# Values of attention without the per-head product: the query matrix is folded into the output projection

## What was changed

The V groups are gone from PE, and their read-out from ACT. `place_v` copies from `x_tok`, the normalised tokens, and so SP's load of the next tokens now also waits for the four copies. The query matrices, in a second layout `w_fold` (16 more small loads), are multiplied once into the output projection: two matmuls into `acc[1]` after the prologue. The split of that matrix into two fp16 halves reads PSUM, and DVE takes its maximum and minimum there (used in the check of the last batch in place of a third square on POOL). With V out of the table, `schedule` spreads what is left over the same 64 steps.

```diff
-FC, Y, PROJ, XT, Q, C, V = "fc", "y", "proj", "xt", "q", "c", "v"
-COST = {FC: 1.28, Y: 5.12, PROJ: 1.28, XT: 0.5, Q: 0.64, C: 0.43, V: 0.64}
+FC, Y, PROJ, XT, Q, C = "fc", "y", "proj", "xt", "q", "c"
+COST = {FC: 1.28, Y: 5.12, PROJ: 1.28, XT: 0.5, Q: 0.64, C: 0.43}
...
-PREP = [(XT, k) for k in range(4)] + [(Q, k) for k in range(4)] + [(C, k) for k in range(2)] \
-    + [(V, k) for k in range(4)]
+PREP = [(XT, k) for k in range(4)] + [(Q, k) for k in range(4)] + [(C, k) for k in range(2)]
...
-            sp.wait_ge(w_set, 1)
+            sp.wait_ge(w_set, 2)
...
+            for h in range(H):
+                p = STRIP * (h % G) + DH * (h // G % 2)
+                sp.dma_start(w_fold[p:p + DH, h // 8, p:p + DH], wq_e[h, :, :]).then_inc(fold_in, 16)
...
                     wait_apart(sp, s.pe_done[XT], b * 4)
-                    if exact:
-                        wait(sp, s.q_out, b * 32)
+                    wait_apart(sp, s.vones_set, b * 4)
                     sp.dma_start(x_tok[:, :, :], x_v[b, :, :, :]).then_inc(s.x_in, 16)
...
-                    for t in range(2):
-                        for chunk in range(KD):
-                            tokens = slice((2 * k + t) * P, (2 * k + t + 1) * P)
-                            ins = product(bank[:, t * D + chunk * P:t * D + (chunk + 1) * P],
-                                          lambda x: xn_t16[:, x, chunk, tokens], lambda x: w_q16[:, x, chunk, :])
-                    return ins
...
+                for chunk in range(KD):
+                    ins = nc.tensor.matmul(acc[1][:, chunk * D:(chunk + 1) * D], w_fold[:, chunk, :], wp_stage[:, chunk, :],
+                                           start=True, stop=True)
+                ins.then_inc(folded, 1)
...
-                    elif kind == V:
-                        wait(act, s.vones_set, b * 4)
-                        act.wait_ge(s.pe_done[V], b * 4 + (k + 1))
-                        nc.scalar.activation(v_stage[:, 2 * k:2 * k + 2, :], bank[:, :].rearrange("p (t d) -> p t d", t=2),
-                                             ACT.Copy, scale=1.0 if exact else 1.0 / (XS * WS)).then_inc(s.v_staged, 1)
...
+                def split_fold():
+                    split_lo(w_p16, fold_bank, wp_split)
+                    nc.vector.tensor_reduce(fold_range[:, 0:1], fold_bank, AX.XY, ALU.max).then_inc(used_set, 1)
+                    nc.vector.tensor_reduce(fold_range[:, 1:2], fold_bank, AX.XY, ALU.min).then_inc(wp_split, 1)
...
-                    wait_apart(pool, s.v_staged, b * 4 + 4)
+                    wait_apart(pool, s.xn_set, b * 8 + 8)
                     at = 16 * (g % 2)
                     nc.gpsimd.tensor_copy(v_ones[:, :, G * g:G * g + G, at:at + DH],
-                                          v_stage[:, :, G * g * DH:(G * g + G) * DH].rearrange("p t (h e) -> p t h e", h=G)).then_inc(s.vones_set, 1)
+                                          x_tok[:, :, G * g * DH:(G * g + G) * DH].rearrange("p t (h e) -> p t h e", h=G)).then_inc(s.vones_set, 1)
...
-                        if (kind, k) == (V, 3):
-                            tasks += [(max(done[n] + 1, TT * (NG + g + 1) + ROUND - 1), 1, place_v, (b + 1, g)) for g in range(NG)]
                     if not last:
                         tasks.append((20, 0, inv_std, (b + 1,)))
+                        tasks += [(TT * (NG + g + 1) + ROUND - 1, 1, place_v, (b + 1, g)) for g in range(NG)]
```

More of the change, by code:

```diff
@@ L223, in build @@
         c_row = sb("c_row", [H, N], FP16)
-        v_stage = sb("v_stage", [P, TT, D], FP32)
+        q_store = sb("q_store", [P, TT, D], FP32)
         v_ones = sb("v_ones", [P, TT, H, STRIP], FP32)
@@ L255, in build @@
         used_all = x_tok[0:1, 0, 0:P]
[L258 removed]
+        q_own = q_store[:, :, :].rearrange("p t d -> p (t d)").rearrange("p (k n) -> p k n", k=KD)
         q_rows = [stack[:, :, :].bitcast(FP32) for stack in (key_stack, query_stack)]
@@ L271, in build @@
         wp_stage = s_b[:, :].rearrange("p (g d) -> p g d", g=NG // 2)
-        fc_rows, proj_again = x_tok, v_stage
+        fc_rows, proj_again = x_tok, q_store
+        fold_bank = acc[1][:, :].rearrange("p (g d) -> p g d", g=NG // 2)
         row_norms = var_eps
-        wp_again = q_lo[:, 0, :].bitcast(FP32)
+        fold_range = sb("fold_range", [P, 2], FP32)
         wq_squares = q_hi[:, 0, 0:2 * KD * P].bitcast(FP32)
@@ L418, in run @@
                     load_x(0)
-                    for dst, src in ((w_fc[:, :, :], wfc_t), (w_proj[:, :, :], wproj_t), (w_p[:, :, :], wp_s)):
+                    for dst, src in ((w_fc[:, :, :], wfc_t), (w_proj[:, :, :], wproj_t), (wp_stage, wp_s)):
                         sp.dma_start(dst, src).then_inc(w_again, 16)
@@ L498, in aux_part @@
                         wait(pe, *before)
-                    if not exact and kind in (FC, Y, PROJ, Q, V):
+                    if not exact and kind in (FC, Y, PROJ, Q):
                         ins = paired(b, kind, k, part, bank)
@@ L535, in aux_part @@
                                                    start=chunk == 0, stop=chunk == KD - 1)
[L536 to L541, removed]
                     if part == PARTS[kind] - 1:
@@ L549, in pv @@
                         wait(pe, s.acct_set, b * 8 + (unit - 1))
+                        if not exact and unit == 1:
+                            pe.wait_ge(wp_split, 3)
                         if half == 0:
@@ L614, in body @@
                     steps, _ = schedule(groups)
-                    order = ([(0, V, 2), (0, V, 3)] if first else [(b - 1, Y, 2), (b - 1, Y, 3)]) \
+                    order = ([(0, kind, k) for kind, k in prep_groups(exact)[-2:]] if first else [(b - 1, Y, 2), (b - 1, Y, 3)]) \
                         + [(b + offset, kind, k) for offset, kind, k in groups]
@@ L680, in run @@
                 for n, (kind, k) in enumerate(prep_groups(exact)):
-                    if (kind, k) == (V, 0) and not exact:
-                        act.wait_ge(fc_staged, 16)
-                        nc.scalar.activation(w_fc16[:, 0, :, :], fc_stage, ACT.Copy, scale=WS).then_inc(fc_split, 1)
-                    if kind in (XT, V):
+                    if kind == XT:
                         evac(0, kind, k, aux[n % 2])
+                if not exact:
+                    act.wait_ge(fc_staged, 16)
+                    nc.scalar.activation(w_fc16[:, 0, :, :], fc_stage, ACT.Copy, scale=WS).then_inc(fc_split, 1)
+                else:
+                    act.wait_ge(folded, 2)
+                    nc.scalar.activation(w_p[:, :, :], fold_bank, ACT.Copy).then_inc(fold_again, 1)
                 def split_proj():
@@ L756, in q_split @@
                     if exact:
+                        wait(dve, s.q_out, b * 32)
                         nc.vector.tensor_scalar(q_own[:, chunk, cols], bank[:, :], 1.0, None, ALU.mult).then_inc(s.qlo_set, 1)
@@ L967, in body @@
                         tasks.append((2, -1, split_lo, (w_proj16, proj_stage, proj_split)))
-                        tasks.append((2, 0, split_lo, (w_p16, wp_stage, wp_split)))
+                        tasks.append((2, 0, split_fold, ()))
                     for unit in range(UNITS - 1):
```

55 lines of the change are left out of this document (28 added, 27 removed).

## What the kernel has to compute

```python
xn = _layernorm(x)                                   # x: (16, 1024, 256)
xh = xn.reshape(B, N, 16, 16)
q = einsum('bnhd,hed->bnhe', xh, Wq)                 # one 16x16 matrix per head
scores = einsum('bnhe,bmhe->bhnm', q, q) / NORM      # NORM = 16 ** -0.5
attn = softmax(scores, axis=-1)
res = einsum('bhnm,bmhe->bnhe', attn, q)             # q is the value too
s = res.reshape(B, N, 256) @ Wp.T + bp
h = square(relu(xn @ W_fc.T))                        # 1024 wide
y = h @ W_proj.T                                     # then 5 steps of a spiking unit
out = x + s * silu(spike_rate(y))
```

## The kernel as it stood

| | |
|---|---|
| median of 3 runs | 2662.93 us (2661.62 to 2669.45) |
| profiled execution | 2663.11 us |
| its span in the profile | 2658.1 us |
| PE busy | 2491.2 us, 94% |
| ACT busy | 2111.4 us, 79% |
| DVE busy | 1391.3 us, 52% |
| POOL busy | 728.0 us, 27% |
| granted PE clock, mean | 0.988 |

### Its profile

How to read it: one execution, slowest core, us unless ns; L and a number is a source line. 1 busy time by engine, 2 the same in 40 slices (tenths; PEclk the granted TensorE clock), 3 DMA queues, 4 the chain that set the end, 5 groups by cost and what they waited for, 6 DMA issues and landing times.

```text
span 2658.1 us, 55164 instructions
## 1 busy us (share of the span) xinstructions
PE 2491.2 (94%) x18944; PEld 966.0 (36%) x18944; DVE 1391.3 (52%) x2453; ACT 2111.4 (79%) x2309; POOL 728.0 (27%) x682
## 2 busy tenths in 40 slices
PE   5999999999999999999999999999999999999997
PEld 2333333333333333333333333333333333333333
DVE  5545645456454555545455464554645645456463
ACT  3888888788887878878878887878887888788885
POOL 3313323133231332312222232331313323033240
PEclk8999999999999999999999999999999999999998
DMA  3021020211202012030110302102021020211200
GB/s 119 25 69 45 24 83 8 75 40 37 77 1 86 28 45 69 1 97 17 57 57 10 89 17 66 48 17 82 17 69 45 29 85 1 77 38 39 95 1 26
DMA packets 61079, 127.05 MB, mean 48 GB/s; under 512 B 15378, under 2 KB 16659, under 8 KB 58387
## 3 DMA queue, kind: packets, MB, share of 16 engines
q1 hardware_dynamic: 60818, 123.50, 15.0%
HBM read 89.36 MB, written 34.08 MB: 46 GB/s over the span
## 4 chain that ended last, share of the span: by engine, by line
PE 80%; issue 5%; ACT 5%; DVE 3%; ACTq 0%; DVEq 0%
PE acc L555 34%; PE aux L459 26%; PE scores L581 19%; ACT e L713 4%; PE aux L534 1%; DVE h_t L801 0%; DVE r L795 0%; DVE xn_t L782 0%; DVE q_hi L761 0%; DVE q_lo L763 0%; ACT v_stage L665 0%; PE aux L524 0%; ACT xn_t L658 0%; DVE cnt L811 0%; ACTq L292 0%
## 5 line engine op out<-in xcount | busy, mean ns | idle before, releaser
L713 ACT ACTIVATE e<-scores 128x1024 f32<-128x1024 f32 x2048 | 1985.8, 1022 | 497.2 <-PE scores L581 493.5
L555 PE MATMUL acc<-e,v_ones 128*32 128x512 f32 x8192 | 997.1, 605 | 0.2
L581 PE MATMUL scores<-query_stack,key_stack 49*128 49x512 f16 x4096 | 639.7, 384 | 55.0 <-issue 30.9
L1021 POOL TENSOR_TENSOR r_squared<-r 128x512 f32<-128x512 f32 x256 | 266.6, 1041 | 801.6 <-DVE r L795 788.6
L581 PEld LDWEIGHTS scores<-query_stack,key_stack 49*128 49x128 f16 x4096 | 168.8, 93 | 699.0 <-ACT e L713 544.8
L555 PEld LDWEIGHTS acc<-e,v_ones 128*32 128x32 f32 x8192 | 215.3, 109 | 481.3 <-issue 479.0
L459 PE MATMUL aux<-w_proj,h_t 128*128 128x256 f16 x3072 | 374.5, 273 | 12.6 <-ACT v_stage L665 12.6
L459 PE MATMUL aux<-xn_t,w_fc 128*128 128x512 f16 x1536 | 372.6, 382 | 2.2 <-DVE h_t L801 2.2
L459 PEld LDWEIGHTS aux<-w_proj,h_t 128*128 128x128 f16 x3072 | 283.5, 98 | 114.7 <-issue 66.0
L1024 POOL TENSOR_TENSOR h_t<-r_squared,h_t 128x512 f16<-128x512 f32 x256 | 309.0, 1207 | 36.7
L795 DVE TENSOR_SCALAR r<-aux 128x512 f32<-128x512 f32 x256 | 174.8, 683 | 241.9 <-PE aux L459 239.2
(11 more groups left out here) (66 smaller groups left out, 1152.4 us busy)
## 6 DMA issues: line engine op xcount, KB each, us to landing
key_stack<-q_scratch SPq DMA_DIRECT2D x384, 64.0 KB
query_stack<-q_scratch SPq DMA_DIRECT2D x384, 64.0 KB
x_tok<-x SPq DMA_DIRECT2D x16, 1024.0 KB, 4.9
x_out<-x SPq DMA_DIRECT2D x32, 512.0 KB, 3.8
out<-x_out SPq DMA_DIRECT2D x32, 512.0 KB, 2.6
q_scratch<-q_hi SPq DMA_DIRECT2D x32, 256.0 KB
q_scratch<-q_lo SPq DMA_DIRECT2D x32, 256.0 KB
query_stack<-c_scratch SPq DMA_DIRECT2D x128, 4.0 KB
```

Of the source, the lines that this page charges most:

```text
L555: ins = nc.tensor.matmul(acc[unit % 2][STRIP * n:STRIP * (n + 1), :], v_ones[:, j, G * g + n, :], e[:, tile, n % 2, :], start=j == 0, stop ...
L581: return nc.tensor.matmul(bank, key_stack[base:base + 49, at, j * P:(j + 1) * P], query_stack[base:base + 49, at, half * HALF:(half + 1) * ...
L713: nc.scalar.activation(e[:, tile % NE, :, :], scores[tile % 2][:, :, :], ACT.Exp, scale=4.0 if exact else SCORE_SCALE).then_inc(s.exp_done, 1)
L1021: nc.gpsimd.tensor_tensor(r_squared[:, :], tile, tile, ALU.mult).then_inc(s.rsq_set, 1)
```

## Expected

PE was taken to set the pace, with a 4.68 us floor per round. Inner batches +1, clock +7 and first batch -2.5 gave +5.5 us on 2663.1 us: 2668 us, range 2638 to 2692.

## Measured

The kernel now needs 1.2% less time.

The kernel before takes 2664.82 us, the changed kernel **2632.44 us** (median of 4 runs, 2629.32 to 2633.23): a ratio of 0.9882, 95% interval 0.9866 to 0.9898. I had forecast 2668 us, with a range of 2638 to 2692. The profiled execution takes 2632.66 us around a span of 2629.0 us.

The account below looks back on a forecast made before the run.

Parts of the forecast that it names:

- Work, floor and waits: Inner batches: -3.1 us work removed, +0.9 under the round floor, -1.8 waits that go, +4.1 new waits; +0.1 us each.
- round 50: Y2 needs C0's bank, whose read-out stands behind normalise of unit 5 on DVE: a new wait of 2.55 us.
- round 30: FC8's read-out on DVE stands behind the spikes of Y1: a new wait of 1.55 us for PE.
- Q1: PE's 1.88 us stop for XT3's read-out stays, split by Q0; its wait for xn_t would be about 1.4 us.
- five-piece rounds: Rounds with five pieces stay at 4.68 us, the floor of a round, which less PE work cannot shorten.
- the loop-back's idle time: PE idles 2.0 to 2.7 us before a batch's first scores; clock falls followed 3 of 14, used for the clock term.
- Clock, +7 us: PE's granted clock falls after waits: 13 falls instead of 9, 4 x 1.6 = +7 us, between -5 and +26.
- the 6 that I had named as a sign of being wrong: The forecast would be wrong if the clock row showed more than 20 or fewer than 6 falls.
- First batch -2.5 us: Batch 0: neither new wait can arise; 3.1 us gained less about 1 us under the floor, -2.5 us (0 to -5).
- Edges 0: Prologue and last batch: new loads, folding matmuls, split reductions and the later token load stay hidden, change 0.
- Rival B: Inner batches: both new waits don't arise or are short; -3.4 us per batch, 2613 us without both; chance 0.15 (partly or fully).

Follow-up runs that it names:

- a_act12: Changed kernel with 12 more idle instructions on ACT in the loop body, one behind every fifth step; 2642.63 us (one run).
- a_pe96: Changed kernel with 96 more idle instructions on PE in the loop body, at the ends of rounds; 2649.03 us (one run).
- a_pp188_t: Changed kernel, loop untouched, with 188 idle instructions on PE ahead of the loop (also written without _t); 2627.60 us (4 runs), 0.9855.
- b_pp66_t: Kernel before, loop untouched, with 66 idle instructions on PE ahead of the loop; 2631.16 us (5 runs), 0.9881.
- b_pp66_r2: Kernel before, loop moved by 66 instructions, FC0's relu and square put ahead of normalise of unit 7 of the batch before; 2627.23 us, 0.9870.
- a_fix3: Changed kernel with three lines of DVE's order altered, for the normalise of units 5 and 7 and the spikes of Y1; 2560.01 us (4 runs), 0.9611.
- b_pp33: Kernel before, loop untouched, with 33 idle instructions on PE ahead of the loop; 2635.19 us (one run).
- a_pp60: Changed kernel, loop untouched, with 60 idle instructions on PE ahead of the loop; 2632.78 us (one run).
- a_pp27: Changed kernel, loop untouched, with 27 idle instructions on PE ahead of the loop; 2637.60 us (one run).

## Review

### Why the prediction was wrong

- **Work, floor and waits, +0.1 us per batch: right.** Between kernels without a stop it is +0.05 us (0.7 / 14). The parts are right too: round 50 was to wait 2.55 us and waits 2.47; round 30 was to wait 1.55, and waits 1.40; Q1 waits 1.23 us (about 1.4 forecast); five-piece rounds are 4.68 us.
- **The step that failed is one that the forecast never wrote down as a step: it left out the loop-back's own stop from the sum of an inner batch, and so put its change at nothing.** It read the loop-back's idle time, used it for the clock alone, and carried it unchanged through a change that takes 95 instructions out of PE's loop and 188 from ahead of it. It was 30.9 us in one row of the list of waits, with "issue" as its releaser: nothing in the data flow explained it, so nothing in the data flow had to keep it. The runs showed in its place: moved by 66 instructions, the kernel before loses the stop too. With the falls of the clock that go, less the wait that comes out from under it, that is 31.2 us, nearly all of the result. (The forecast counted 14 loop-backs with idle time; there are 13.)
- **Clock, +7 us: wrong in sign here, and not a quantity that a rate gives.** The changed kernel has 3 falls in its batches where I took 13, fewer than the 6 that I had named as a sign of being wrong. Behind the same wait of about 2.5 us there are 2 in the changed kernel, 8 in `a_act12`, 13 in `a_pe96`, 1 in `a_pp188_t`; behind the same 1.88 us none in `b_pp66_t`, 7 in `b_pp66_r2`. Each of these is a count in one profiled execution. How much of the difference is the kernel's and how much the execution's is not shown: the five runs of `b_pp66_t` have mean clocks from 0.991 to 0.994 and lie 9.4 us apart. For `a_pe96` (0.984, one run) and `b_pp66_r2` (0.989 to 0.990 in four runs) the clock lies below every run of the kernel beside which they stand. What sets the clock off stays open.
- **First batch -2.5 us: measured -3.3. Edges 0:** the prologue gave 1.3 us; the last batch lost 3.7, -1.6 by the change (149.2 in `a_pp188`) and +5.3 by the stops at the exit, of PE and of ACT, and a fall of the clock behind them.
- **Rival B** (no waits, 2613 us) didn't come, but its size was near: it had -3.4 us per batch, and with the waits mended it is -3.95; `a_fix3` shows its mechanism. I read "as DVE's order stands" correctly and gave no place to the thought that three lines would mend it.

The sum: inner batches -31.2 (place) + 0.7 (the change) + 2.6 (falls of the clock around rounds 50 and 52, which `a_pp188_t` has fewer of) = -27.9 us. What is inferred only is that the stop is a fetch of instructions. For it: at all 39 loop-backs with a stop (`before`, `b_pp33`, `a_pp60`) a 16 KB packet of instructions starts 2.7 to 3.4 us before the scores that end the stop. In the kernel before, that packet starts about 3.6 us behind the PV of round 62; moved by 33 instructions, 2.3; moved by 66, 0.5 to 1.2; and the stop is 2.4 us, 1.0 and none. Against it: in the changed kernel, `a_pp27` and `a_pp188` a packet starts 3.5 to 4.2 us behind that PV at nearly all loop-backs too, and nothing stops.

### What to carry to other kernels

A wait on "issue" at a loop's back edge can depend, as here, on where the loop stands in the instruction stream: before a change is judged, pad the kernel before by some dozens of idle instructions ahead of the loop and compare with that, since otherwise each edit tests its place too. An engine's removed work is worth only what the read-outs in its place let through: look first for what the other engine's list puts in front of the read-out, and mend that order with the change. Judge a variant by its round lengths as well as its total: twice here the total agreed with a theory that the rounds refuted.

### What was not expected of the hardware

- The same loop, moved by 66 instructions, is 31 us faster; moved by 33, the stop is 1.0 us in place of 2.4.
- A loop of 2050 PE instructions had no stop, one of 1985 none, those of 2049 and 1954 had one or none by their place. The Trainium skill's figure of 2048 instructions held ("Runtime: NRT & Kernel Launch", section "🔬 Instruction fetch mechanics") didn't tell them apart.
- PE's granted clock falls behind a wait of about 2.5 us in 1 to 13 of 14 batches, in kernels that differ by shifts that leave the wait as it is (one profiled execution each).
- Leaving the loop has stops of its own in some places, on PE and on ACT: with the fall of the clock behind them 5.3 us in the changed kernel, none in `a_pp188`.
